# A fused transformer layer: softmax numerators leave PSUM by ScalarE, the division follows in three separate VectorE steps

### What does this kernel compute?

```python
h = layernorm(x) * (1 + ca) + sa
q, k, v = heads(h @ Wq.T), heads(h @ Wk.T), heads(h @ Wv.T)    # 16 heads of 64
sim  = einsum('bhid,bhjd->bhij', q, k) + relative_bias          # causal, 2048 x 2048
attn = softmax(sim, axis=-1)
out  = einsum('bhij,bhjd->bhid', attn, v)
x = x + ga * (out @ Wo.T + bo)
h = layernorm(x) * (1 + cb) + sb
x = x + gb * (round_to_int8(h) @ ternary_W.T + bias)
```

### What does the change do?

At the end of a pair ScalarE copies the numerators from `p_o` into `sQ`, between the first and the second exponential of the next pair; VectorE at that place only transposes the sums out of `p_o`. The next pair's first product waits for these two. VectorE inverts after the next pair's second step, and transposes back and multiplies, now `sQ` by `sall` into `sQ`, after its fourth step. `NORMED`, which holds back the output product's filler parts at the start of a stage, becomes 4 for stage 0, which has no such parts.

```diff
-NORMED = (2, 4, 4, 4)
+NORMED = (4, 4, 4, 4)
...
         if kt == 0 and s:
             order.append(("NM", s - 1))
+            later[s] = ("NR", s - 1)
+            later[s + 2] = ("NX", s - 1)
         order += [("EX", s + 1), ("EM", s + 1)]
+        if s in later:
+            order.append(later[s])
...
-    order.append(("NM", end))
+    order += [("NM", end), ("NR", end), ("NX", end)]
...
                 if kt == 0 and s:
-                    e.wait_ge(v_nrm, PAIRS_BEFORE[s])
-                products()
-                sums().then_inc(t_pv, 1)
+                    e.wait_ge(a_num, PAIRS_BEFORE[s])
+                    e.wait_ge(v_turn, PAIRS_BEFORE[s])
...
+            def turn_sums(s):
+                e.wait_ge(t_pv, s + 1)
+                e.transpose(sturn[:].rearrange("p a b -> p (a b)"), p_o[:, 512:1024]).then_inc(v_turn, 1)
+
+            def invert(s):
...
+                e.wait_ge(v_turn, n + 1)
+                e.reciprocal(sinv[:], sturn[:, :, 0]).then_inc(v_rec, 1)
+
             def normalise(s):
...
-                e.wait_ge(t_pv, s + 1)
-                e.transpose(sturn[:].rearrange("p a b -> p (a b)"), p_o[:, 512:1024]).then_inc(v_turn, 1)
-                e.wait_ge(v_turn, 2 * n + 1)
-                e.reciprocal(sinv[:], sturn[:, :, 0]).then_inc(v_rec, 1)
                 e.wait_ge(v_rec, n + 1)
-                e.transpose(sall[:], sinv[:].unsqueeze(2).to_broadcast([128, NT, 32])).then_inc(v_turn, 1)
-                e.wait_ge(v_turn, 2 * n + 2)
-                e.tensor_mul(sQ[qc % 2][:, d, :], p_o[:, 0:512], sall[:]).then_inc(v_nrm, 1)
+                e.transpose(sall[:], sinv[:].unsqueeze(2).to_broadcast([128, NT, 32])).then_inc(v_all, 1)
+                e.wait_ge(v_all, n + 1)
+                e.wait_ge(a_num, n + 1)
+                e.tensor_mul(sQ[qc % 2][:, d, :], sQ[qc % 2][:, d, :], sall[:]).then_inc(v_nrm, 1)
...
+            def numerators(s):
+                qc, d, _ = STEPS[s]
+                e.wait_ge(t_pv, s + 1)
+                e.activation(sQ[qc % 2][:, d, :], p_o[:, 0:512], AF.Identity, bias=F0, scale=F1).then_inc(a_num, 1)
```

More of the change, by code:

```diff
@@ L219, in _make_order @@
             put_out(("T1", 1, 1))
+    later = {}
     order += [("QK", 0), ("QK", 1)]
@@ L473, in build_nc @@
         v_bn1, v_st1, g_r1, a_z1, a_ht = (sem(n) for n in ("v_bn1", "v_st1", "g_r1", "a_z1", "a_ht"))
-        a_p, v_p, v_turn, v_rec, v_nrm = (sem(n) for n in ("a_p", "v_p", "v_turn", "v_rec", "v_nrm"))
+        a_p, v_p, a_num, v_turn, v_rec, v_all, v_nrm = (
+            sem(n) for n in ("a_p", "v_p", "a_num", "v_turn", "v_rec", "v_all", "v_nrm"))
         v_mg, v_gat, v_wo, v_un, v_wf, v_bo, v_ca, v_cb = (
@@ L691, in weighted @@
                     e.wait_ge(v_set, 1)
[L692 to L695, removed]
-                                 start=(kt == 0), stop=(kt == 4 * qc + 3), tile_position=(0, o))
[L698 to L705, removed]
-                    e.wait_ge(v_nrm, PAIRS_BEFORE[s])
-                products()
-                sums().then_inc(t_pv, 1)
+                if kt == 0 and s:
+                    e.wait_ge(a_num, PAIRS_BEFORE[s])
+                    e.wait_ge(v_turn, PAIRS_BEFORE[s])
+                for hb in (0, 1):
+                    o = 64 * hb
+                    m = e.matmul(p_o[o:o + 64, qoff:512], sV[:, kt, 2 * d + hb, :], sP[:, s % 4, hb, qoff:512],
+                                 start=(kt == 0), stop=(kt == 4 * qc + 3), tile_position=(0, o))
+                for hb in (0, 1):
+                    o = 64 * hb
+                    m = e.matmul(p_o[o:o + 64, 512 + qoff:1024], ones64[:], sP[:, s % 4, hb, qoff:512],
+                                 start=(kt == 0), stop=(kt == 4 * qc + 3), tile_position=(0, o))
+                m.then_inc(t_pv, 1)
             def projected(t, half, first, end):
@@ L951, in near @@
                              sE[:, 2 * d:2 * d + 2, skip:skip + width]).then_inc(v_p, 1)
+            def turn_sums(s):
+                e.wait_ge(t_pv, s + 1)
+                e.transpose(sturn[:].rearrange("p a b -> p (a b)"), p_o[:, 512:1024]).then_inc(v_turn, 1)
+            def invert(s):
+                qc = STEPS[s][0]
+                n = PAIRS_BEFORE[s]
+                e.wait_ge(v_turn, n + 1)
+                e.reciprocal(sinv[:], sturn[:, :, 0]).then_inc(v_rec, 1)
             def normalise(s):
@@ L1040, in vector @@
                 elif item[0] == "NM":
+                    turn_sums(item[1])
+                elif item[0] == "NR":
+                    invert(item[1])
+                elif item[0] == "NX":
                     normalise(item[1])
@@ L1179, in scalar @@
                     integers(item[1])
+                elif item[0] == "NM":
+                    numerators(item[1])
                 elif item[0] == "Z1":
```

### What did one profiled run look like?

One profiled execution on the slowest core, in us unless ns is written; L12 is line 12 of the kernel. 1 busy time (PEld: TensorE's weight loads), 2 busy tenths in 40 slices (PEclk: granted clock), 3 DMA queues, 4 the chain that ended last, 5 costly groups with the idle time before them and its releaser, 6 DMA issues.

```text
span 715.5 us, 12487 instructions; the slowest of 8 cores (706.8 to 715.5 us)
## 1 busy us (share of the span) xinstructions
PE 608.0 (85%) x3665; PEld 245.9 (34%) x3665; DVE 355.6 (50%) x683; ACT 389.6 (54%) x484; POOL 103.1 (14%) x215
## 2 busy tenths in 40 slices
PE   1768879799899887899889969979999898997956
PEld 0443334344344333233333323333333233332422
DVE  3212345343276896564622467463233654543685
ACT  2133554446366545457767646555777577776141
POOL 6341112222231011011100010000000000000110
PEclk9999999899999998899999999999999899999997
DMA  7999965735687313136310120422320010201102
GB/s 218 329 227 206 249 213 147 207 119 207 156 248 245 70 19 89 38 111 89 90 60 1 16 31 31 109 83 52 67 31 1 1 60 1 89 2 59 60 31 88
DMA packets 23309, 74.24 MB, mean 104 GB/s; under 512 B 3520, under 2 KB 3552, under 8 KB 21840
## 3 DMA queue, kind: packets, MB, share of 16 engines
q0 software_dynamic: 16240, 51.87, 29.6%
q1 hardware_dynamic: 7008, 21.58, 8.8%
HBM read 78.16 MB, written 9.96 MB: 123 GB/s over the span
## 4 chain that ended last, share of the span: by engine, by line
PE 55%; DVE 15%; issue 10%; DMA 9%; ACT 7%; POOL 2%; DVEq 1%; ACTq 0%; POOLq 0%; SPq 0%
PE p_f L616 12%; PE p_o L695 8%; PE p_s L677 7%; PE p_f L630 6%; PE p_o L701 6%; DMA wo_s<-wqk 5%; PE p_f L753 5%; ACT sP L1098 4%; PE p_f L724 4%; DMA dtau<-staub 3%; DVE x L971 2%; DVE sall L962 2%; DVE sturn L958 2%; PE p_f L645 1%; DVE sam L992 1%
## 5 line engine op out<-in xcount | busy, mean ns | idle before, releaser
L1098 ACT ACTIVATE sP<-p_s 128x1024 bf16<-128x1024 f32 (+1 forms) x320 | 268.5, 893 | 126.4 <-PE p_s L677 125.1
L950 DVE TENSOR_TENSOR sP<-sP,sE 128x480 bf16<-128x480 bf16 (+2 forms) x152 | 51.9, 360 | 175.3 <-ACT sP L1098 175.1
L695 PE MATMUL p_o<-sP,sV 128*64 128x512 bf16 (+3 forms) x640 | 116.8, 364 | 19.2 <-DVE sQ L964 13.4
L701 PE MATMUL p_o<-sP,ones 128*64 128x512 bf16 (+3 forms) x640 | 111.6, 353 | 0.0
L677 PE MATMUL p_s<-sQ,sK 64*128 64x512 bf16 (+3 forms) x640 | 92.9, 357 | 8.3 <-ACT sP L1098 6.5
L616 PE MATMUL p_f<-hT,wqk_s 128*128 128x512 bf16 x368 | 93.7, 390 | 6.1 <-DVE x L971 2.2
L695 PEld LDWEIGHTS p_o<-sP,sV 128*64 128x64 bf16 x640 | 37.7, 109 | 87.7 <-issue 75.5
L630 PE MATMUL p_f<-wv_s,hT 128*128 128x512 bf16 x240 | 59.8, 392 | 6.3 <-DVE clm L879 2.9
L753 PE MATMUL p_f<-wf_s,qT 128*128 128x512 bf16 x208 | 54.8, 393 | 9.1 <-DVE x L971 4.6
L724 PE MATMUL p_f<-wo_s,sQ 128*128 128x512 bf16 x213 | 56.5, 387 | 0.0
L1211 POOL DMA_DIRECT2D wqk_s<-wqk x40 | 22.1, 553 | 217.8 <-PE p_f L616 187.6
(11 more groups left out here) (135 smaller groups left out, 661.4 us busy)
## 6 DMA issues: line engine op xcount, KB each, us to landing
wmb<-wmb POOLq DMA_DIRECT2D x32, 512.0 KB, 6.7
wqk_s<-wqk POOLq DMA_DIRECT2D x40, 256.0 KB, 4.1
wma<-wma POOLq DMA_DIRECT2D x8, 1024.0 KB, 21.2
x<-x SPq DMA_DIRECT2D x15, 512.0 KB, 3.6
out<-x SPq DMA_DIRECT2D x15, 512.0 KB, 2.6
sx<-x POOLq DMA_DIRECT2D x10, 512.0 KB, 10.0
sx_first<-x POOLq DMA_DIRECT2D x6, 512.0 KB, 30.8
wst<-wo SPq DMA_DIRECT2D x6, 512.0 KB, 5.9
```

The source lines that it names most:

```text
L695: e.matmul(p_o[o:o + 64, qoff:512], sV[:, kt, 2 * d + hb, :], sP[:, s % 4, hb, qoff:512], start=(kt == 0), stop=(kt == 4 * qc + 3), tile_p ...
L701: m = e.matmul(p_o[o:o + 64, 512 + qoff:1024], ones64[:], sP[:, s % 4, hb, qoff:512], start=(kt == 0), stop=(kt == 4 * qc + 3), tile_posit ...
L950: e.tensor_mul(sP[:, s % 4, :, lo:lo + width], sP[:, s % 4, :, lo:lo + width], sE[:, 2 * d:2 * d + 2, skip:skip + width]).then_inc(v_p, 1)
L1098: e.activation(sP[:, s % 4, :, qoff:512], p_s[s % 2][:].rearrange("p (h j) -> p h j", h=2)[:, :, qoff:512], AF.Exp, bias=EXPB, scale=F1).t ...
```

### How long did it take before?

| | before |
|---|---|
| time, median of 3 runs | 718.35 us (718.18 to 719.92) |
| the profiled execution's own time | 717.04 us |
| its span (slowest core, 5) | 715.5 us, of cores from 706.8 to 715.5 |
| granted TensorE clock, core 5 | 0.962 |
| TensorE busy | 608.0 us (85%) |
| ScalarE busy | 389.6 us (54%) |
| VectorE busy | 355.6 us (50%) |
| TensorE busy from 250 to 400, 400 to 550, 550 to 670 us | 90%, 89%, 89% |
| ScalarE busy in the same stretches | 61%, 62%, 67% |

### What did the forecast say?

The prediction took TensorE to bound the kernel where the change acts. Its terms, -10 + 4 - 1, gave -7 us, taken as -6 us for waits that move to other engines: 712.5 us, range 707 to 718 us.

### What happened to the run time?

The kernel now needs 3.1% less time.

| | before | after |
|---|---|---|
| time, median | 718.36 us (718.18 to 719.92) | 697.01 us (693.82 to 698.10) |
| ratio | | 0.9691, 95% interval 0.9656 to 0.9726 |
| span of the profiled execution's slowest core | 715.5 us | 692.3 us |
| its own time | 717.04 us | 693.82 us |
| attention part, mean of the 8 cores | 593.9 us | 573.2 us |

The change made the kernel 21.4 us faster, 3.1%. The attention part is the time from the first exponential to the last two, taken from every core's trace, and 20.7 us of the gain lie there. The part ahead of it ends at 66.2 and 65.5 us, and the tail takes 52.3 and 52.0 us.

What follows compares the result with a forecast made beforehand.

Steps and rivals of the forecast that it cites:

- The release of `p_o`: At changes of pairs, `p_o` comes free over 1 us earlier, removing 10 of TensorE's 13.4 us of waits.
- The copies: 31 ScalarE copies push back second exponentials; charged 4 us, about 0.3 us at half of the changes of pairs.
- VectorE's split work: VectorE's division in smaller pieces lets evictions and diagonal multiplies through sooner, counted as 1 us gained.
- The way to the other side: Late exponentials hold TensorE 0.6 us at nearly all 31 changes, 19 us against 13.4 removed, about 724 us; slower 0.12.

Runs made afterwards that it cites:

- copy alone: Changed kernel, but VectorE does all four division instructions in one go at the change of pairs and the next pair's first product waits for the multiply; 718.27 us.
- release alone: Changed kernel, but VectorE does all four division instructions in one go; the next pair's first product waits only for ScalarE's copy and the first transpose; 711.81 us.

### Why was the prediction wrong?

The prediction was 712.5 us with a range of 707 to 718, and the time is 697.01 us: the direction was right, the size too small by a factor of more than three.

**The main cause** of the gain is that most of VectorE's division no longer stands in front of VectorE's evictions at a change of pairs. With ScalarE's copy and the early release but all four division instructions in one go the kernel took 711.81 us; postponing the inversion and, by a block, the second transpose and the multiply makes it 697.01 us. That is 14.8 of the 21.4 us. In this step TensorE's waits in the attention part fell from 58.6 to 50.2 us, of which the filler's waits for VectorE went from 24.7 to 18.8 us, and its busy time fell from 527.8 to 521.2 us, with 35.0 and then 18.3 us at 1.2 GHz (means of 8 cores). VectorE works in order, and TensorE's filler has two PSUM banks. At the last change of pairs in stage 2 the eviction of the queries started at 479.31 us, right behind the 2.68 us of division, though the product had ended at 476.57; TensorE idled for 3.74 us. After the change it was 2.13 us there. On the queue, the Trainium skill, "PSUM — Partial Sum Buffer", section "Engine vs sequencer instructions", says: "ScalarE/VectorE/GpSimdE queues are strict FIFO." The trace agrees: the 0.74 us eviction waited behind the multiply that nobody but the next pair needed.

**The release of `p_o`, taken as 10 of 13.4 us.** The size was about right. With the copy alone the first product still waited 11.0 us (mean of 8 cores), with the early release 0.7 us.

**The copies, charged at 4 us.** In waits the size was about right, in time no cost showed. TensorE's wait for exponentials rose from 6.6 us to 10.1 us in the changed kernel. But with the copy alone and the old wait the kernel took 718.27 us against 718.7 for the kernel before, ratio 1.000 (0.9983 to 1.0018): the wait for exponentials rose to 9.0 us there, and the wait for the multiply fell from 13.4 to 11.0. Taken together, copy and early release brought 6.5 us, close to the 6 us that these two terms add up to.

**VectorE's split work, counted as 1 us.** This step failed. It is the term that measured 14.8 us. The rows that spoke against 1 us were in the waits of TensorE: four waits of 3.7, 3.5, 2.5 and 2.2 us, 11.9 us in sum, for VectorE's work on filler results (`sQ`, `x`, `a2r`, `x`) that stood behind the division in its queue, directly or with one instruction between. I had read only the waits for the multiply and for the exponentials. After the change the four are 5.9 us in sum. I had taken the wait named after the division's result to be all that the division costs; in an in-order queue it also costs what is queued behind it. Which of VectorE's results gained was tested in part: moving the division only behind the next pair's diagonal multiply, which exists at this place in stage 0 alone, brought nothing (713.27 us; stage 0 took 128.8 us, against 128.7 with the release alone and 124.6 after the change). So it is the work of the filler. Among that the evictions are the ones that TensorE is seen to wait for; no run moved them apart from the rest.

**The clock, not in the sum.** TensorE ran at 1.2 GHz for 39.7 us of the attention part before and for 18.3 us after. Comparing the 8 cores of each run, which fall to 1.2 GHz at different places, a straight line through them makes the attention part longer by 0.30 to 0.45 us for each microsecond at 1.2 GHz, by run. For the 21.4 us fewer that is an estimate of 6.4 to 9.7 us; cores with more such time may also have waited more, so it is no clean price. It fits TensorE's busy time, which fell from 527.5 to 521.2 us with the same matmuls. By the Trainium skill, "TensorE: Matmul & The Clock Gate", section "Terms", the penalty is about the throttled time times one minus the ratio of clock pulses passed, which is half of it at 1.2 GHz, and gives an estimate of 10.7 us. The measured slope is less, and it decides. The lower clock follows the long waits: with the order of the division changed and no early release a core had 17.5 waits of 1.8 us or more and 72.5 us at 1.2 GHz, with release alone 9.9 and 35.0, after the change 6.0 and 18.3, with the division behind all filler work 2.3 and 9.4. That the waits bring the clock down is read from this order and from places like the one in stage 2, where 1.2 GHz set in during a wait of 3.74 us; no run changed the clock by itself.

**The way to the other side**, ScalarE's late exponentials costing 0.6 us at nearly all 31 changes, did not come about: that wait grew from 6.6 to 10.1 us in all, not by 19.

**The postponing does not stand alone.** Putting the whole division behind the filler's work without the early release took 758.14 us, with 61.0 us of TensorE waiting for the multiply on one core; the same order with the early release took 687.35 us. The copy is what makes the postponing possible, and the postponing is where most of the time is. The changed kernel does not yet take all of it. Its inversion still stands ahead of the evictions of the block, and its second transpose and multiply ahead of those of the next: in stage 0 TensorE waited 2.96 us for `clm` (L880), which came behind these two, and 1.2 us with the whole division behind the filler's work of its own block. That kernel is 9.7 us better; how the 9.7 us divide between the two places, no run shows.

### What carries over to other kernels?

When a long job on an in-order engine is on the critical path, price what queues behind it as well as who waits for its result: list all waits of the bottleneck engine for that engine, also those for instructions that the change doesn't touch. Copy a shared PSUM tile out early and cheaply, and put all arithmetic whose result is wanted late behind the evictions on which the bottleneck waits now. Moving work later without first freeing what it holds can cost more than it brings: here 40 us.

### What did the runs show of the hardware?

Time at 1.2 GHz was no random share of the run. Most falls came at the same steps on most cores, and most with a long TensorE wait in or right ahead of them: 60 of 66 falls in the attention part before the change and 33 of 38 after it began during a wait of 1.8 us or more or within 5 us of its end, but only 9 of 19 with the whole division behind the filler's work. Orders of work with fewer such waits (12.6 down to 2.3 a core) took the time at 1.2 GHz from 39.7 to 9.4 us in the attention part (means of 8 cores). A wait of 3.74 us cost more than itself: from its last 0.7 us on, TensorE had a clock of 0.50 for 6.80 us, with two products at 0.64 us instead of 0.41.

VectorE's multiply of 512 columns by an f32 operand took as long with the other operand as bf16 in SBUF (0.69 us, after the change) as with it as f32 in PSUM (0.69 us, before), so the multiply itself became no longer by reading `sQ`.
